# Routing normalisation of the second attention moved from VectorE to GpSimd for tiles 0 to 13

## The chip, the cores and the metric

One core of a Trainium2 chip runs the whole kernel in one launch. The metric is the device time in microseconds (us). A comparison runs the kernel before and a changed one on the same chip. One execution of each kernel is profiled.

## What is computed

The input `x` has 2 x 1024 tokens of 256 values. Four blocks follow each other, each on a layer norm of `x` and added to `x`: cross attention over 77 context rows (16 heads of 16) with a bias; a mixture of 32 experts, top 4, with a shared expert; a second cross attention with biases and a mask; and a mixture of 8 experts of which each token takes one.

```python
def _layernorm(x, axis=-1, eps=1e-05):
    m = jnp.mean(x, axis=axis, keepdims=True)
    v = jnp.var(x, axis=axis, keepdims=True)
    return (x - m) / jnp.sqrt(v + eps)
...
    x = x + _L0_xattn_ref(_layernorm(x), ctx_1024, fside_1x1xSxS2_0, ...)
    x = x + _L0_ffn_ref(_layernorm(x), ...)
    x = x + _L1_xattn_ref(_layernorm(x), ctx_1024, ctx_1024, mask_BxSxS2_if1, ...)
    x = x + _L1_ffn_ref(_layernorm(x), ...)
```

What matters here lies in the third block and the routing of the fourth: every token's row is normalised once ahead of the second attention (`xn`) and once behind it (`xr`), and the expert is the index of the largest of 8 logits of the second one.

## The kernel before

The 2048 tokens are 16 tiles of 128 rows. Every engine has its own program, written out by hand, and the engines meet in counting semaphores. Each engine runs its instructions in the order written, so a wait holds everything behind it on that engine. There are five stages: first attention with routing, shared expert, 32 experts, second attention with routing, 8 experts.

The second attention (`attention(1)`) is a software pipeline. Step t works on several tiles at once: it normalises tile t + 3 for the attention (`xn`), makes the queries and scores of tile t + 2, the exponentials of tile t + 1, turns P and multiplies by the values for tile t, projects tile t - 1, adds it to `x` and normalises it for the routing (`xr`), and reads the logits of tile t - 2 and its rank in tile t - 3. Steps run from -5. On TensorE, ScalarE and VectorE the last step is 14, and a part written out apart (`last_tile1`) does the rest; there VectorE normalises tiles 14 and 15 itself (`normed`). On GpSimd the steps run to 18.

In one step the engines do this, in the order of their programs:

- VectorE: reading of rank and logits (L1406, L1409); second half of the maxima (L1381); adding the projection to `x` (L1424); two of four combines of expert rows into `x` for tile t + 3 (L1372); statistics and variance for tile t - 1, then for tile t + 3 (L1295, L1300, L1304); from step 6 on the one-hot rows of older tiles (L1763 to L1777); reciprocal and scaling of the attention's result (L1473, L1475); the norm `xr` of tile t - 1 and, after a small sum (L1485), the norm `xn` of tile t + 3, both on L1308; four copies of scores out of PSUM with the mask added (L1502), with the first two combines of tile t + 4 between them; first half of the maxima.
- GpSimd: the reciprocal root of the variance, as a power, for tile t - 1 (L568), then for tile t + 3 (L573); indirect loads ("gathers") of expert rows, five in each of steps -1 to 6, four in steps 7 and 8 and none later (L580); the addition of the output bias to tile t + 2 of `x` (L587).
- ScalarE: evictions of transposes and queries (L665 to L690), 16 exponentials of one head each (L702), evictions of the routing's transposed row and of the result's (L709, L713).
- TensorE: turning of P (L849), logits (L877), output projection (L886), transposes of `xn` (L896), more of P (L849 to L902), query projection (L909), values (L923), scores (L938), transposes of `xr` (L957), transposes of the result (L967).
- SP's queue: `xr` is saved to memory (L444, semaphore `saved`), then the row of `x` (L518), then quarters of the weights of the last stage (L536), which wait for steps of TensorE.

`xr` and `xn` have two buffers each. Before a norm writes `xr[u]`, the program waits until TensorE has transposed and SP's queue has saved what was there two tiles earlier. In the first attention GpSimd also subtracts the maxima, over 1232 columns (L592); at the start it casts a 128 x 128 table (L558).

Of the kernel before, what the change touches and what calls it, by code (L numbers as in the profile page):

```python
# [18 lines left out]
ALU = mybir.AluOpType  # L19
# [7 lines left out]
NT = N // P  # L27
# [33 lines left out]
def need(eng, sem, n):  # L61

    if not isinstance(n, int) or n > 0:
        eng.wait_ge(sem, n)
# [8 lines left out]
def turns(tiles, v, n=4):  # L73

    return (tiles - v + n - 1) // n


def build(nc, A):
    ctx = ExitStack()
    with ctx:  # L80
        def sb(name, shape, dt=F32):
            return ctx.enter_context(nc.sbuf_tensor(name, shape, dt))
# [4 lines left out]
        def cut(region, at, shape, dt=F32):  # L87

            n = int(np.prod(shape))
            words = n if dt in (F32, I32, U32) else (n + 1) // 2  # L90
            v = region[:, at:at + words]
            if dt != F32:
                v = v.bitcast(dt)
            if len(shape) > 1:
                names = "abcd"[:len(shape)]
                v = v.rearrange(f"p ({' '.join(names)}) -> p {' '.join(names)}",
                                **dict(zip(names, shape)))
            return v, at + words
# [31 lines left out]
        x, _ = cut(X, 0, (NT, D))  # L130
# [99 lines left out]
        xn = [sb(f"xn{i}", [P, D]) for i in range(2)]  # L230
        xr = [sb(f"xr{i}", [P, D]) for i in range(2)]
# [7 lines left out]
        mv = sb("mv", [P, 4, 2])  # L239
        ve = sb("ve", [P, 4])  # L240
        rstd = sb("rstd", [P, 4])
# [63 lines left out]
        def phase_barrier(eng, k):  # L305

            eng.drain().then_inc(phase_end, 1)  # L307
            eng.wait_ge(phase_end, 5 * k)
# [37 lines left out]
        RT, RTL = Sems("rt", saved=2), [Sems("rt0"), Sems("rt1")]  # L346
# [24 lines left out]
        def par(j, n=2):  # L371

            return (place[0] + j) % n

        def attention_steps(step, last=NT + 2):

            for t in range(-5, last + 1):
                place[0] = t % 2
                step(t)

        def rows_asked(t):

            if t < -5:
                return 0
            ahead = TOPK * (t + 6) if t < -1 else TOPK * 4 + (TOPK + 1) * (t + 2)
            return min(NT * TOPK, ahead, TOPK * (t + NYG + 4))
# [36 lines left out]
        def on(t, j, tiles=NT):  # L423

            return not isinstance(t, int) or 0 <= t + j < tiles
# [126 lines left out]
        @block.gpsimd  # L552
        def _(pool):
            pool.memset(ones16[:, :], 1.0).then_inc(ones_set, 1)
            tri_f = chosen[:, 0:2 * P // E0, :].rearrange("p t e -> p (t e)").bitcast(F32)
            pool.dma_start(tri_f, A["tri"]).then_inc(tri_in, 16)
            pool.wait_ge(tri_in, 16)
            nc.gpsimd.tensor_copy(tri[:, :], tri_f)  # L558

            def attention(l):  # L560
                T, TL = AT, ATL[l]

                def step(t):
                    n = t + NT * l
                    if on(t, -1):
                        pool.wait_ge(RT["ve"], n)
                        u = 2 + par(-1)
                        pool.tensor_tensor(rstd[:, u:u + 1], ve[:, u:u + 1], neg_half[:, :],  # L568
                                           ALU.pow).then_inc(RT["rstd"], 1)
                    if on(t, 3):  # L570
                        pool.wait_ge(T["ve"], n + 4)
                        u = par(3)
                        pool.tensor_tensor(rstd[:, u:u + 1], ve[:, u:u + 1], neg_half[:, :],  # L573
                                           ALU.pow).then_inc(T["rstd"], 1)
                    if l == 1:
                        for a in range(rows_asked(t - 1), rows_asked(t)):
                            i, j = a // TOPK, a % TOPK
                            if j == 0:
                                need(pool, TL["x_comb"], i - NYG + 1)
                            pool.indirect_dma_start(  # L580
                                yg[:, (i % NYG) * TOPK + j, :], None, y_d,
                                bass.IndirectOffsetOnAxis(slot[:, a:a + 1], 0)).then_inc(TL["gath"][i % NYG], 16)
                    if l == 1 and on(t, 2):
                        if t == -2:
                            pool.wait_ge(bo_in, 16)
                        pool.wait_ge(T["xn"], n + 3)
                        pool.tensor_tensor(x[:, t + 2, :], x[:, t + 2, :], bo_b, ALU.add).then_inc(TL["x_bias"], 1)  # L587
                    if l == 0 and on(t, 2):
                        u = par(2)
                        pool.wait_ge(T["mx"], 2 * n + 6)  # L590
                        s3 = sc[u].rearrange("p (h k) -> p h k", h=H)
                        pool.tensor_tensor(s3, s3, mx[u][:, :].unsqueeze(2).to_broadcast([P, H, S2]),  # L592
                                           ALU.subtract).then_inc(T["sub"], 1)

                attention_steps(step)

            pool.wait_ge(ctx_in, 16 * 3)
            attention(0)

            for u in range(2):  # L600
                pool.wait_ge(RT["saved"][u], 16 * NT // 2)
            pool.wait_ge(R0["idx_all"], 1)
            for i in range(TILES0):
                need(pool, EX[0]["xt_mm"], i - NXG + 1)
                pool.indirect_dma_start(xg0[i % NXG], None, xn_d[0], bass.IndirectOffsetOnAxis(idx_all[:, i:i + 1], 0)  # L605
                                        ).then_inc(EX[0]["gath"][i % NXG], 16)
            phase_barrier(pool, 1)
            attention(1)

            X1, last_row = EX[1], pool.snap(N - 1)  # L610
            for u in range(2):
                pool.wait_ge(RT["saved"][u], 16 * NT)
            pool.wait_ge(R1S["x_saved"], 16 * NT)
            pool.wait_ge(R0["idx_all"], 2)

            def gather(dst, src, i, landed_on):
                pool.indirect_dma_start(dst, None, src, bass.IndirectOffsetOnAxis(idx_all[:, i:i + 1], 0),
                                        bounds_check=last_row, oob_is_err=False).then_inc(landed_on, 16)

            def rows(i):  # L620
                need(pool, X1["xt_mm"], i - 3)
                gather(xg1[i % 4], xn_d[1], i, X1["gath"][i % 4])

            def residual(i):
                need(pool, X1["y2"], i - 1)
                gather(x3g[i % 2], x3_d, i, X1["gath3"][i % 2])

            def results(i):
                pool.wait_ge(X1["y2"], i + 1)
                pool.indirect_dma_start(A["out"], bass.IndirectOffsetOnAxis(idx_all[:, i:i + 1], 0), y1[i % 2], None,  # L630
                                        bounds_check=last_row, oob_is_err=False).then_inc(X1["out"][i % 4], 16)

            for s in range(-4, TILES1):
                if on(s, 4, TILES1):
                    rows(s + 4)
                if on(s, 1, TILES1):
                    residual(s + 1)
                if on(s, 0, TILES1):
                    results(s)
            for v in range(4):  # L640
                pool.wait_ge(X1["out"][v], 16 * turns(TILES1, v))
            phase_barrier(pool, 2)
# [647 lines left out]
        def _(dve):  # L1290
# [15 lines left out]
            def layer_norm(R, dst, t, n, u):  # L1306
                dve.wait_ge(R["rstd"], n + 1)
                dve.tensor_scalar(dst[:, :], x[:, bass.ds(t, 1), :].rearrange("p a n -> p (a n)"),  # L1308
                                  mv[:, u, 0:1], rstd[:, u:u + 1], ALU.subtract, ALU.mult).then_inc(R["xn"], 1)
# [40 lines left out]
            def attention(l):  # L1350
# [33 lines left out]
                def step(t):  # L1384


                    n = t + NT * l
# [82 lines left out]
                    if on(t, 0):  # L1470
# [4 lines left out]
                        dve.tensor_tensor(o_sb[:, :].rearrange("p (h d) -> p h d", h=H), o3[:, :, 0:DH],  # L1475
                                          rs[:, :].unsqueeze(2).to_broadcast([P, H, DH]),
                                          ALU.mult).then_inc(T["on"], 1)
                    if on(t, -1):
                        u = par(-1)
                        need(dve, RT["xt_mm"], n - 2)  # L1480
                        need(dve, RT["saved"][u], 16 * ((n - 1) // 2))
                        layer_norm(RT, xr[u], t - 1, n - 1, 2 + u)
# [4 lines left out]
                    if on(t, 3):  # L1487
                        u = par(3)
                        need(dve, T["xt_mm"], n + 2)
                        layer_norm(T, xn[u], t + 3, n + 3, u)  # L1490
                    if on(t, 2):
                        u = par(2)
# [474 lines left out]
```

## Time and profile before

| what | value |
|---|---|
| median of 3 runs | 792.7 us (792.34 to 795.69) |
| profiled execution, its own time | 789.84 us |
| its span | 788.0 us |
| TensorE busy | 726.0 us (92%) |
| VectorE busy | 451.6 us (57%) |
| ScalarE busy | 321.9 us (41%) |
| GpSimd busy | 306.8 us (39%) |
| mean granted clock of TensorE | 0.982 of full speed |
| steps 2 to 12 of the second attention (471.95 to 572.14) | 100.19 us |

The span is that of the trace, from its first to its last instruction; the execution's own time holds 1.8 us more. PE is TensorE's matmul, PEld its weight load, DVE is VectorE, ACT ScalarE, POOL GpSimd, SP the engine that issues most transfers. An "L" with a number is the line of the kernel. Times in the rows are us from the start of the span unless marked ns. An instruction's duration overlaps the start of the next one on its engine somewhat, so the chain of waits gives it a little less.

### The profile page before, as it was taken

What the parts mean: (1) busy time and instruction counts of PE and PEld (TensorE: products, weight loads), DVE (VectorE), ACT (ScalarE), POOL (GpSimd) and SP (SyncE); (2) the same over time, 40 slices, a digit from 0 to 9 for tenths busy, and PEclk for the clock granted to TensorE, in tenths of its full rate; (3) what the DMA queues carried; (4) which work ended last, traced back from release to release, by engine and by line L of the source; (5) the groups of instructions that cost most, each with busy time, mean ns of one, the idle gap of its engine ahead of it and who ended that gap; (6) DMA issues with size and microseconds to landing.
All of it is one profiled execution on the core that took longest, in us unless ns stands there. A gap on an engine that the chain in (4) does not pass through costs nothing.

```text
span 788.0 us, 15429 instructions
## 1 busy us (share of the span) xinstructions
PE 726.0 (92%) x4587; PEld 590.1 (75%) x4597; DVE 451.6 (57%) x1653; ACT 321.9 (41%) x998; POOL 306.8 (39%) x331
## 2 busy tenths in 40 slices
PE   8799999999999899999995789988896999999994
PEld 4678888756666688888883377777784999999993
DVE  2788989554985544333332699999965223233231
ACT  1345555422222255555552377777761222212210
POOL 1243434200001455555541787764102344344421
PEclk9999999999999999999998799999999999999997
DMA  7523433330000455555594335765531655655530
GB/s 207 180 94 102 147 102 121 114 128 20 21 15 12 99 161 161 162 162 162 150 138 107 92 101 165 222 196 171 142 104 43 194 178 176 197 182 167 201 129 5
DMA packets 64181, 103.05 MB, mean 131 GB/s; under 512 B 20145, under 2 KB 42113, under 8 KB 63860
## 3 DMA queue, kind: packets, MB, share of 16 engines
q1 hardware_dynamic: 52852, 72.88, 29.4%
q0 software_dynamic: 10976, 27.22, 14.3%
q10 hardware_dynamic: 288, 2.10, 0.7%
q8 instruction: 39, 0.64, 0.3%
q14 instruction: 26, 0.21, 0.1%
HBM read 82.83 MB, written 22.07 MB: 133 GB/s over the span
## 4 chain that ended last, share of the span: by engine, by line
PE 68%; DVE 19%; DMA 4%; issue 3%; ACT 2%; POOL 2%; SPq 0%; DVEq 0%; POOLq 0%; ACTq 0%
PE bank L1266 10%; PE bank L1281 10%; PE bank L1212 9%; PE bank L1137 7%; PE bank L923 6%; DVE U L1502 5%; PE bank L1225 5%; PE bank L1184 4%; DVE mx L1381 3%; PE bank L909 3%; DVE X L1372 2%; PE bank L1203 2%; PE bank L808 2%; DMA expert_out<-U 2%; PE bank L849 2%
## 5 line engine op out<-in xcount | busy, mean ns | idle before, releaser
L605 POOL DMA_INDIRECT U<-normed,idx_all x95 | 90.3, 950 | 159.7 <-DVE idx_all L1756 92.2
L1212 PE MATMUL bank<-R,U 128*128 x380 | 98.3, 381 | 0.0
L1266 PE MATMUL bank<-X,R 128*128 128x128 f32 x736 | 86.0, 275 | 0.0
L1266 PEld LDWEIGHTS bank<-X,R 128*128 128x128 f32 x736 | 84.1, 192 | 0.1
L1281 PE MATMUL bank<-R,X 128*128 (+1 forms) x368 | 83.1, 380 | 0.0
L580 POOL DMA_INDIRECT R<-expert_out,slot x64 | 61.9, 967 | 35.9 <-SPq L307 18.4
L1861 DVE TENSOR_TENSOR U<-U,bank 128x128 f32<-128x128 f32 x95 | 27.3, 287 | 84.1 <-ACT U L767 83.9
L1281 PEld LDWEIGHTS bank<-R,X 128*128 128x128 f32 x368 | 68.4, 191 | 8.2
L1212 PEld LDWEIGHTS bank<-R,U 128*128 128x128 f32 x380 | 64.9, 191 | 5.4 <-issue 0.2
L702 ACT ACTIVATE U<-U,mx 128x77 f32<-128x77 f32 x256 | 65.5, 351 | 0.1
L592 POOL TENSOR_TENSOR U<-U,mx 128x1232 f32<-128x1232 f32 x16 | 36.0, 2248 | 73.5 <-DVE mx L1381 73.5
L1890 DVE TENSOR_SCALAR X<-bank,U 128x128 f32<-128x128 f32 x92 | 25.9, 344 | 60.5 <-PE bank L1266 43.2
L1137 PE MATMUL bank<-R,xT 128*128 128x512 f32 x128 | 60.1, 594 | 0.0
L630 POOL DMA_INDIRECT out<-U,idx_all x23 | 23.6, 1027 | 89.7 <-DVE U L1901 84.9
L1225 PE MATMUL bank<-R,U 128*128 x190 | 56.9, 382 | 0.0
L763 ACT ACTIVATE U<-bank 128x128 f32<-128x128 f32 x95 | 26.3, 277 | 59.7 <-PE bank L1219 59.7
L1381 DVE TENSOR_REDUCE mx<-U 128x8 f32<-128x616 f32 x64 | 49.6, 781 | 0.0
L849 PE MATMUL bank<-ident,U 128*128 128x128 f32 x248 | 39.4, 283 | 10.9 <-ACT U L702 7.7
L784 ACT ACTIVATE X<-bank 128x256 f32<-128x256 f32 x23 | 8.8, 383 | 93.0 <-PE bank L1255 93.0
L568 POOL TENSOR_TENSOR rstd<-ve,neg_half 128x1 f32<-128x1 f32 x32 | 18.1, 565 | 73.7 <-DVE ve L1304 73.7
L759 ACT ACTIVATE U<-bank 128x256 f32<-128x256 f32 x95 | 36.4, 383 | 21.4 <-PE bank L1203 21.4
L808 PE MATMUL bank<-ones 128*128 128x512 bf16 x115 | 31.6, 426 | 12.3 <-DMA R<-expert_out,slot 10.7
(241 smaller groups left out, 1518.2 us busy)
## 6 DMA issues: line engine op xcount, KB each, us to landing
R<-in_w SPq DMA_DIRECT2D x21, 1024.0 KB
R<-in_w SPq DMA_DIRECT2D x40, 256.0 KB, 3.0
R<-in_gu SPq DMA_DIRECT2D x8, 1024.0 KB, 6.7
expert_out<-U SPq DMA_DIRECT2D x48, 128.0 KB
expert_out<-xr SPq DMA_DIRECT2D x47, 128.0 KB
normed<-xr SPq DMA_DIRECT2D x32, 128.0 KB, 3.0
R<-in_down SPq DMA_DIRECT2D x8, 512.0 KB, 3.8
x<-X SPq DMA_DIRECT2D x16, 128.0 KB, 3.0
```

Of the source, the lines that this page charges most:

```text
L580: pool.indirect_dma_start(yg[:, (i % NYG) * TOPK + j, :], None, y_d, bass.IndirectOffsetOnAxis(slot[:, a:a + 1], 0)).then_inc(TL["gath"][i ...
L605: pool.indirect_dma_start(xg0[i % NXG], None, xn_d[0], bass.IndirectOffsetOnAxis(idx_all[:, i:i + 1], 0)).then_inc(EX[0]["gath"][i % NXG], 16)
L702: ins = act.activation(sc[u][:, h * S2:(h + 1) * S2], sc[u][:, h * S2:(h + 1) * S2], ACT.Exp, bias=mx[u][:, h:h + 1])
L808: pe.matmul(bank[b][:, :], ones16[:, :], ones16[:, 0:1].to_broadcast([P, 512]), start=True, stop=True)
L849: mm = pe.transpose(bank[5 + g][:, (c % 4) * P:(c % 4 + 1) * P], sc[u][:, c * P:(c + 1) * P], ident[:, :])
L923: mm = pe.matmul(bank[7][:, HEAD0[c] * VC:HEAD0[c] * VC + cols], pT[0:rows, c, :], vbd[l][0:rows, batch(t, 0) * PC + c, 0:cols], start=(c ...
L1137: mm = pe.matmul(bank[2 * v + a][:, :], xT[:, c, :], sgu_w[:, c, a * FS:(a + 1) * FS], start=(c == 0), stop=(c == KC - 1))
L1212: mm = pe.matmul(bank[2 + u][:, 0:2 * F0], xgT0[u][:, c, :], gu_w[:, c, bass.ds(e, 1), :].rearrange("p a n -> p (a n)"), start=(c == 0), s ...
L1225: pe.matmul(bank[6 + u][:, 0:D], hT0[u], down_w[:, bass.ds(e, 1), :].rearrange("p a n -> p (a n)"), start=True, stop=True).then_inc(X0["dn ...
L1266: mm = pe.matmul(bank[1 + 2 * v + f // 4][:, (f % 4) * P:(f % 4 + 1) * P], w1_of[v][:, c, f * P:(f + 1) * P], xgT1[v][:, c, :], start=(c = ...
L1281: mm = pe.matmul(bank[6 + u][:, 0:D], hT1[u][:, c, :], w2_w[:, bass.ds(e, 1), c, :].rearrange("p a n -> p (a n)"), start=(c == 0), stop=(c ...
L1381: dve.tensor_reduce(mx[u][:, 8 * g:8 * g + 8], s3[:, 8 * g:8 * g + 8, :], AX.X, ALU.max, negate=(l == 1)).then_inc(T["mx"], 1)
```

## The change

In the steps 1 to 14 of the second attention GpSimd, behind its power for tile t - 1, waits for the two conditions of the `xr` buffer and for its own power, and then writes `xr` itself. VectorE leaves the norm out there. `xr` counts the same semaphore (`xn` of the routing), for which TensorE's transposes and the save on SP's queue wait.

```diff
@@ attention(l) on GpSimd, step(t)
                         u = 2 + par(-1)
                         pool.tensor_tensor(rstd[:, u:u + 1], ve[:, u:u + 1], neg_half[:, :],
                                            ALU.pow).then_inc(RT["rstd"], 1)
+                        if l == 1 and t < NT - 1:
+                            need(pool, RT["xt_mm"], n - 2)
+                            need(pool, RT["saved"][par(-1)], 16 * ((n - 1) // 2))
+                            pool.wait_ge(RT["rstd"], n)
+                            pool.tensor_scalar(xr[par(-1)][:, :], x[:, t - 1, :], mv[:, u, 0:1], rstd[:, u:u + 1],
+                                               ALU.subtract, ALU.mult).then_inc(RT["xn"], 1)
                     if on(t, 3):
                         pool.wait_ge(T["ve"], n + 4)
@@ attention(l) on VectorE, step(t)
-                    if on(t, -1):
+                    if on(t, -1) and (l == 0 or t >= NT - 1):
                         u = par(-1)
                         need(dve, RT["xt_mm"], n - 2)
                         need(dve, RT["saved"][u], 16 * ((n - 1) // 2))
                         layer_norm(RT, xr[u], t - 1, n - 1, 2 + u)
```

## Rows read from the trace of the kernel before

**Rows 1.** The page: busy us of each engine (share of the span) and its instructions.
```profile
PE 726.0 (92%) x4587; PEld 590.1 (75%) x4597; DVE 451.6 (57%) x1653; ACT 321.9 (41%) x998; POOL 306.8 (39%) x331
```
**Rows 2.** Windows, steps 2 to 12: start:end, length, busy of each engine, clock, DMA, GB/s.
```profile
489.83:498.76 8.93, 8.15 (x62) 6.79 (x63) 8.16 (x32) 7.04 (x25) 6.88 (x9) 1.00 0.76 226
...
563.43:572.14 8.71, 7.99 (x62) 6.93 (x63) 8.27 (x33) 7.04 (x25) 1.82 (x3) 1.00 0.53 139
sum 100.19, PE 89.77 PEld 74.78 DVE 95.96 ACT 77.51 POOL 55.08; mean PE 8.16 PEld 6.80 DVE 8.72 ACT 7.05 POOL 5.01
```
**Rows 3.** Chain of waits, step 4: start us, us, engine, tile and line.
```profile
489.83 0.44 PE bank L896 x2
...
494.10 0.27 DVE rs L1473
...
495.20 0.32 DVE xn L1308
...
498.76 0.44 PE bank L896 x2
```
**Rows 4.** Timeline of GpSimd, step 4: start us, us, instruction, idle before and its releaser.
```profile
493.41 0.56 POOL L568 TENSOR_TENSOR rstd<-ve,neg_half 128x1 f32<-128x1 f32 x1 [0.43 <-DVE ve L1304]
...
501.11 0.74 POOL L587 TENSOR_TENSOR X<-X,U 128x256 f32<-128x256 f32 x1
502.28 0.56 POOL L568 TENSOR_TENSOR rstd<-ve,neg_half 128x1 f32<-128x1 f32 x1 [0.43 <-DVE ve L1304]
```
**Rows 5.** Timeline of VectorE, steps 4 and 5.
```profile
494.73 0.40 DVE L1308 TENSOR_SCALAR xr<-X,mv,rstd 128x256 f32<-128x256 f32 x1
...
495.12 0.40 DVE L1308 TENSOR_SCALAR xn<-X,mv,rstd 128x256 f32<-128x256 f32 x1
...
495.83 0.47 DVE L1372 SCALAR_TENSOR_TENSOR X<-R,wgt,X 128x256 f32<-128x256 f32 x1
...
504.05 0.59 DVE L1308 TENSOR_SCALAR xn<-X,mv,rstd 128x256 f32<-128x256 f32 x1
```
**Rows 6.** Single lines, whole run: ns least/median/most, first and last start; L573's last: who waited.
```profile
L1308 DVE TENSOR_SCALAR xr<-X,mv,rstd x32: 402/403/933, 44.2 to 596.5; 128x256 f32<-128x256 f32 x32
...
L587 POOL TENSOR_TENSOR X<-X,U x16: 713/736/980, 449.8 to 574.4; 128x256 f32<-128x256 f32 x16
...
L592 POOL TENSOR_TENSOR U<-U,mx x16: 2246/2249/2249, 25.2 to 143.9; 128x1232 f32<-128x1232 f32 x16
...
L558 POOL CAST tri<-chosen x1: 283/283/283, 6.0 to 6.0; 128x128 bf16<-128x128 f32 x1
...
L573 POOL TENSOR_TENSOR rstd<-ve,neg_half x32: 542/547/612, 6.4 to 567.4; 128x1 f32<-128x1 f32 x32
...
  DVE xn L1308: 8.1, 7
```
**Rows 7.** Chain of waits behind the loop: a power and the norm that it releases.
```profile
592.36 0.63 POOL rstd L568
...
593.12 0.43 DVE xr L1308
```
**Rows 8.** Timelines of VectorE and GpSimd in steps 3, 7, 9 and 10.
```profile
482.48 1.15 DVE L1372 SCALAR_TENSOR_TENSOR X<-R,wgt,X 128x256 f32<-128x256 f32 x1
...
482.60 0.74 POOL L587 TENSOR_TENSOR X<-X,U 128x256 f32<-128x256 f32 x1
...
521.80 0.63 POOL L568 TENSOR_TENSOR rstd<-ve,neg_half 128x1 f32<-128x1 f32 x1 [1.62 <-DVE ve L1304]
...
523.26 0.41 DVE L1308 TENSOR_SCALAR xn<-X,mv,rstd 128x256 f32<-128x256 f32 x1
...
540.88 0.93 DVE L1308 TENSOR_SCALAR xr<-X,mv,rstd 128x256 f32<-128x256 f32 x1
...
540.95 0.71 POOL L587 TENSOR_TENSOR X<-X,U 128x256 f32<-128x256 f32 x1
...
548.81 0.55 POOL L568 TENSOR_TENSOR rstd<-ve,neg_half 128x1 f32<-128x1 f32 x1 [7.15 <-DVE ve L1304]
...
550.82 0.41 DVE L1308 TENSOR_SCALAR xn<-X,mv,rstd 128x256 f32<-128x256 f32 x1
```

## The prediction

> **What bounds the kernel now.** I read the page first: TensorE is busy 726.0 of 788.0 us, GpSimd 306.8 [rows 1], but these are averages over five stages, and the change touches one, the second attention. There GpSimd is no idle engine. So the next view is the table of stretches, cut at each start of the queries' transposes (L896), steps 2 to 12 of the second attention [rows 2]. They take 100.19 us, 8.71 to 9.73 each. In step 4 (489.83 to 498.76, 8.93 us) TensorE is busy 8.15, VectorE 8.16, GpSimd 6.88.
>
> The chain of waits says what closes the loop [rows 3]: transposes at 489.83, projections and values on TensorE, reciprocal at 494.10, routing norm `xr` at 494.73 [rows 5], attention norm `xn` at 495.20, copies, maxima and the reading of the logits (L1409) on VectorE, transposes again at 498.76. The norm that moves lies on this loop. A second loop stands close behind: transposes, projection, 16 exponentials on ScalarE, transposes of P, output projection, next transposes. It alone governs the last stretch, 8.71 us [rows 2]. Between 8.93 and 8.71 lies all that a quicker VectorE can get in a typical step: 0.22 us, not the 0.32 that the norm occupies.
>
> GpSimd's rows [rows 4] show a third loop: power for `xr` at 493.41 (released by the variance, L1304), power for `xn` behind it, five gathers in some 6.6 us (1.3 each), bias add at 501.11, and then only 0.43 us of waiting before the next power at 502.28. VectorE starts `xn` at 495.12 and 504.05 [rows 5].
>
> **The change, part by part.** Steps 1 to 14 are concerned; tiles 14 and 15 are normalised behind the loop as before.
>
> Removed from VectorE: 14 norms of 402 to 933 ns, median 403 [rows 6], of which the chain counts 0.32 for one (`xn`, the same operation [rows 3]), as the rest overlaps the next instruction. Added on GpSimd: 14 norms plus a wait on its own power. Call both together C. Nothing in the trace is that instruction. GpSimd's two-input operation takes 736 ns for 256 columns and 2249 ns for 1232 [rows 6]: 1.55 ns a column over a fixed 0.34 us. Its cast of 128 columns takes 283 ns [rows 6]. The norm has the shape of the first, one streamed input like the second, two ALU operations and two scalar columns. Bounds: 0.28 below, 0.74 above if one stream costs no more than two; twice the latter, 1.47, if the two operations are made in two passes. I take 0.60, nearest to the row of the same shape. The wait: a power releases VectorE's norm after 0.13 us (592.36 + 0.63 to 593.12) [rows 7]; a wait on the own engine should be no dearer, and I take 0.10. So C = 0.70, ends 0.38 and 1.57.
> The Trainium skill (GPSIMD Engine Reference, Elementwise — side-by-side cycle accounting) puts a simple body at 1.03 cycles an element, an estimated 0.22 us for 256 at 1.2 GHz beside the dispatch; with the fixed part above C would come to some 0.66 and the sum would be 0.5 us lower; no row here shows a one-input operation of this width.
>
> What is queued behind it: on GpSimd the power for `xn` (L573), which VectorE waits for. So `xn` can't start before the first power + 0.55 + C + 0.54 + 0.11. The 0.55 and 0.54 are the two powers, of 547 ns as a rule [rows 6]. With C = 0.70 that is 1.90 us behind the first power, or 1.98 where that power takes 0.63 [rows 8]. From now on I compare this with today's distance:
> - Step 1: GpSimd runs late already and `xn` waits for it (it is one of 7 waits for L573 in the whole run, 8.1 us [rows 6]): all of C, +0.70.
> - Steps 2 to 5: today 1.93, 1.23, 1.71, 1.77 (step 4: 493.41 to 495.12 [rows 4, 5]; the others read in the same way): 0, +0.67, +0.19, +0.13.
> - Step 6, where VectorE makes more one-hots in between: today 2.02, -0.10.
> - Steps 7 and 8: today 1.46 (521.80 to 523.26 [rows 8]): +0.50 each.
> - Step 9: today 1.99, because `xr` (0.93 from 540.88) stood blocked by the bias add at 540.95 [rows 8]. Now the bias add, which has no gathers ahead of it any more, starts as soon as the power for `xn` ends, and `xn` itself is blocked in the same way: +0.50.
> - Steps 10 to 12: today 2.01, 1.96, 1.96 (548.81 to 550.82 [rows 8]). Release comes about as now, but the bias add holds `xn` to about 2.7 us behind the power, where it now ends at 2.3: +0.40 each. The delay of step 12 isn't paid, as the loop over ScalarE governs from there, in the last stretch of [rows 2].
> Sum of the additions: 0.70 + 0 + 0.67 + 0.19 + 0.13 - 0.10 + 1.00 + 0.50 + 0.80 = +3.9 us.
>
> Given back: the collisions of the bias add with VectorE's combines (L1372). At 482.48 a combine took 1.15 us instead of 0.47, while the bias add ran from 482.60 [rows 8, 5]. They cost 0.68 in step 3, 0.68 in step 6 and 0.83 in step 7. GpSimd's chain gets longer by C, so the bias add of steps 2, 5 and 6 starts about 8.0 us behind its first power (today 7.3 there, 7.7 in step 4 [rows 4]; plus 0.70), some 0.9 us ahead of the next power, when the combines are over: -2.2 us. In steps 8 and 9, with four gathers, it arrives 1.3 us earlier and still collides.
> The Trainium skill (SBUF — State Buffer, SBUF: two separate sides) calls the port pair that the two engines share an exclusive lock, held for a whole instruction; the 933 and 1150 ns agree with it. By that rule the loser waits in full wherever they meet, and it is also what puts `xn` behind the bias add.
>
> Costed at nothing: TensorE's transposes of `xr` (L957) come behind the scores; `xr` would be there 1.35 us behind the power (0.55 + 0.70 + 0.10), at 494.8, before the 495.13 of now (494.73 + 0.40); if it were late, ScalarE's exponentials cover it by over 1 us. The save on SP's queue follows the same count and must land two steps (18 us) later. The two new waits on GpSimd, for transposes and saves of two tiles back, are long met; were they not, gathers would queue behind them. Steps 13 and 14: no `xn` is left, and exponentials govern.
>
> Total: +3.9 - 2.2 = **+1.7 us**. The profiled execution took 789.84 (span 788.0) [rows 1] and would go to 791.5; it lies 2.9 under the median of the three runs, 792.7, so I predict 794.4.
>
> **The rivals.**
> 1. Slower: the norm on GpSimd is dear. The loop of step 4 becomes 502.28 - 495.12 + 0.55 + 0.54 + 0.11 + C = 8.36 + C us; from C = 0.6 it is over today's 8.93, and each further 0.1 costs 1.2 us over twelve steps. From C = 0.9 the sum passes +4.0. At C = 1.1 it is 1.7 + 4.8 = +6.5, or 799.2; at the upper end, 1.57, +12, or 804.8. For: two operations, scalar columns, an engine whose one-column power takes 0.55. Against: the bias add with two full inputs takes 0.74. Chance 0.17.
> 2. The collisions stay, because the bias add is pushed to another combine or to `xn`: +3.9, 796.6. For: there are two combines behind the copies and two later ones to hit. Against: the places worked out above. Chance 0.15.
> 3. Faster: GpSimd is quick (C near 0.4), so VectorE's relief decides and each step falls to ScalarE's loop: 11 x 8.71 = 95.8 against 100.19, -4.4, or 788.3. Against: it needs all collisions gone and steps 7 to 9, where `xn` has only 1.46 us today, faster than 0.55 + 0.38 + 0.54 + 0.11 = 1.58 allows. Chance 0.08; its likelier part, with some of that, is -1.8.
> That the norm stays on VectorE can't be: the loop there ends at step 14, below the condition's bound.
>
> **How the numbers follow.** The forecast has 0.60, with +1.7. Its own range is -1.8 (C = 0.38, collisions gone) to +4. About 0.5% (4.0 us) is what a measurement can tell from no change. Slower by more: rival 1 (0.17) and a good third of rival 2 (0.06), 0.23. Faster by more: 0.05. Within: 0.72. The range, from 790.5 to 799.2, takes in the lower end of C and rival 1 up to C = 1.1, and leaves some 0.2 out.
>
> **What would show it.** A GpSimd norm x14 of about 0.6 us behind the first power; `xn` starting about 1.9 us behind that power, released by L573 instead of by VectorE's own order; VectorE's gap ahead of `xn` in steps 3 to 8; combines back at 0.47 in steps 3, 6, 7; `xn` about 0.9 us long in steps 9 to 12; stretches of some 9.1 us in steps 3 to 6 and 9.3 in 10 to 12. Wrong if the norm takes over 0.8 us or under 0.4, if `xn` still follows VectorE's own order, or if the collisions stand where they did.

## The result, and the profile after

The changed kernel takes 805.8 us as a median of 10 runs (802.5 to 810.1), the kernel before 793.7 in the same comparison: a ratio of 1.0147, with a 95% interval of 1.0117 to 1.0178, or 11.7 us more (9.3 to 14.1). I had forecast 794.4 and a range up to 799.2. The direction of the forecast was right, its size far off. About 0.5 us of the difference lies outside the trace: an execution's own time is 2.3 us longer than its span in the changed kernel and 1.8 before; why, no run shows.

First the page of the changed kernel. Lines behind the change are six higher than before: L1308 is now L1314 and L573 is L579; the new norm is L574.

```profile
span 807.7 us, 15429 instructions
...
PE 735.5 (91%) x4587; PEld 597.1 (74%) x4597; DVE 448.6 (56%) x1639; ACT 322.4 (40%) x998; POOL 324.6 (40%) x345
```

GpSimd has 17.8 us more work in 14 more instructions [rows 1], VectorE 14 instructions less. The single line of the new norm (ns: least, median, most) says what each costs:

```profile
L574 POOL TENSOR_SCALAR xr<-X,mv,rstd x14: 1223/1225/1346, 472.1 to 598.9; 128x256 f32<-128x256 f32 x14
its engine sat idle before it (us, times) until:
  POOL rstd L568: 2.9, 14
```

It is 1.22 us, twice what I had taken, and the idle time between its own power and the norm is 0.20 instead of 0.10 (2.9 us over 14). So C, the term of the prediction for norm and wait together, is 1.42.

The windows of steps 2 to 12, cut as in [rows 2] at the starts of the queries' transposes (columns as there):

```profile
487.61:497.57 9.96, 8.22 (x63) 6.79 (x63) 8.03 (x31) 7.05 (x25) 7.92 (x9) 1.00 0.49 148
497.57:507.53 9.96, 8.22 (x62) 6.78 (x63) 8.03 (x31) 7.05 (x25) 7.93 (x9) 1.00 0.69 192
...
547.78:558.29 10.51, 8.22 (x62) 6.78 (x62) 9.14 (x34) 7.05 (x25) 5.00 (x6) 1.00 0.64 186
...
578.37:587.59 9.22, 8.21 (x62) 6.77 (x62) 7.79 (x32) 7.04 (x25) 3.06 (x4) 1.00 0.45 128
sum 109.99, PE 90.43 PEld 74.60 DVE 93.02 ACT 77.52 POOL 69.51; mean PE 8.22 PEld 6.78 DVE 8.46 ACT 7.05 POOL 6.32
```

109.99 us against 100.19 [rows 2]: 9.8 us of the loss lie here, though every engine has idle time in every stretch. The chain of waits in step 4 shows whose turn it is:

```profile
501.25 0.57 POOL rstd L568
...
502.02 1.23 POOL xr L574
503.24 0.54 POOL rstd L579
...
503.88 0.41 DVE xn L1314
```

In the chain before, VectorE went from its own `xr` straight to `xn` [rows 3, 5]. Now the chain runs through GpSimd: power, norm, second power, and only then `xn`, 2.63 us behind the first power (501.25 to 503.88), where it was 1.71 [rows 4, 5]. That is 0.55 + 1.42 + 0.54 + 0.11, the sum of the prediction with the measured C. The waits of the same stretch (who waited for what: us, times, longest) name it as well, a wait that isn't in that view of the kernel before:

```profile
DVE xn L1314 <- POOL rstd L579: 12.9, 11, 1.3
```

The two profiled spans differ by 19.7 us, more than the two kernels do. TensorE's clock accounts for one part. From the last turning of P in the changed trace on, this row covers the work that took 10.58 us at full clock before (586.38 to 596.96):

```profile
601.91:616.57 14.66, 13.13 (x77) 11.03 (x78) 7.83 (x48) 2.17 (x7) 1.18 (x2) 0.65 0.06 20
```

That is 4.1 us of this one execution. Another 4.2 us had been lost ahead of the second attention (its first gather starts at 433.2 instead of 428.9), in stages that the change doesn't touch. So I read the change from steps 2 to 12, where the clock was 1.00 in both traces, and from the timed runs. The rest of the 11.7 us can be found as well: in step 1 `xn` stands 2.67 us behind the first power instead of 1.26, 1.4 us more, which is all of C; from the end of step 12 to the last turning of P both take the same (14.32 and 14.24 us); and 0.5 us lies outside the span.

### The profile page after: what moved, and what is told of

Same layout as the page of the kernel before. It is cut to its first block, busy times and chain, and to the rows that moved or that the text cites. A ratio compares the mean times of both kernels' runs of the same rounds, so it can differ in the third digit from the quotient of the medians.

```text
span 807.7 us, 15429 instructions
## 1 busy us (share of the span) xinstructions
PE 735.5 (91%) x4587; PEld 597.1 (74%) x4597; DVE 448.6 (56%) x1639; ACT 322.4 (40%) x998; POOL 324.6 (40%) x345
## 4 chain that ended last, share of the span: by engine, by line
PE 63%; DVE 19%; POOL 6%; DMA 5%; issue 3%; ACT 2%; SPq 0%; DVEq 0%; POOLq 0%; ACTq 0%
PE bank L1272 10%; PE bank L1287 10%; PE bank L1218 9%; PE bank L1143 7%; DVE U L1508 5%; PE bank L1231 5%; PE bank L929 4%; PE bank L1190 3%; DVE mx L1387 3%; DVE X L1378 3%; PE bank L1209 2%; POOL R L586 2%; POOL xr L574 2%; DMA expert_out<-U 2%; PE bank L915 2%
## 5 line engine op out<-in xcount | busy, mean ns | idle before, releaser
L671 ACT ACTIVATE U<-bank 128x512 f32<-128x512 f32 x62 | 37.1, 598 | 14.1 <-PE bank L855 11.9
```

What stands on the lines that cost most here:

```text
L671: act.activation(pT[:, 4 * g:4 * g + 4, :].rearrange("p c n -> p (c n)"), bank[5 + g][:, :], ACT.Copy).then_inc(T["pt"], 1)
```

## The experiments

My theory after the result: the loop of a middle step runs from the variance over GpSimd's power, norm and second power to `xn`; each us of C is a us per step, in whatever steps, and VectorE's relief is lost in its wait. Rivals: GpSimd's total load beside the gathers; the SBUF port that it shares with VectorE; a cost of the instruction by itself, whatever its length. Each kernel below was timed against the kernel before.

| run | ratio, 95% interval | steps 3 to 5, us each | steps 10 and 11, us each |
|---|---|---|---|
| before | 1 | 8.93, 8.93, 9.11 | 9.03, 8.96 |
| changed | 1.0147, 1.0117 to 1.0178 | 9.96, 9.96, 9.97 | 10.07, 10.01 |
| norm behind the second power | 1.0011, 0.9995 to 1.0027 | 9.31, 9.31, 9.30 | 9.16, 9.16 |
| norm on both engines | 1.0137, 1.0117 to 1.0157 | 9.85 to 9.86 | 10.01, 9.95 |
| 128 columns | 1.0092, 1.0063 to 1.0122 | 9.53, 9.53, 9.52 | 9.66, 9.59 |
| 64 columns | 1.0075, 1.0047 to 1.0103 | 9.30, 9.32, 9.31 | 9.43, 9.37 |
| 1 column | 1.0049, 1.0025 to 1.0072 | 9.12, 9.13, 9.13 | 9.23, 9.18 |
| ahead, steps 9 to 14 only | 1.0058, 1.0033 to 1.0083 | 9.18, 8.93, 9.11 | 10.06, 10.01 |
| behind, steps 7 to 14 only | 0.9995, 0.9971 to 1.0020 | 9.09, 8.94, 9.11 | 9.16, 9.16 |
| bias add moved, norms on VectorE | 0.9975, 0.9952 to 0.9998 | 8.94, 8.96, 8.96 | 9.03, 8.93 |
| bias add moved, norm behind in 7 to 14 | 0.9974, 0.9954 to 0.9995 | 8.95, 8.96, 8.96 | 8.72, 8.71 |

The steps' lengths are distances between the starts of the queries' transposes in the one profiled execution of each kernel.

**The price alone.** Operations on scratch tiles, added to the kernel before where GpSimd is idle:

```diff
+            for _ in range(3):
+                after(pool.tensor_copy(scr2[:, 0:256], scr[:, 0:256]))
+                after(pool.tensor_scalar(scr2[:, 0:256], scr[:, 0:256], 0.5, None, ALU.mult))
+                after(pool.tensor_scalar(scr2[:, 0:256], scr[:, 0:256], scr[:, 0:1], None, ALU.subtract))
+                after(pool.tensor_scalar(scr2[:, 0:256], scr[:, 0:256], 0.5, 2.0, ALU.subtract, ALU.mult))
+                after(pool.tensor_scalar(scr2[:, 0:1], scr[:, 0:1], scr[:, 0:1], scr[:, 1:2], ALU.subtract, ALU.mult))
...
+                after(pool.tensor_scalar(scr2[:, 0:256], scr[:, 0:256], scr[:, 0:1], scr[:, 1:2], ALU.subtract, ALU.mult))
+                after(pool.tensor_tensor(scr2[:, 0:128], scr[:, 0:128], scr[:, 128:256], ALU.add))
```

> The kernel before, with 27 small operations on scratch tiles added on GpSimd behind the first attention, where it is otherwise idle, each waiting for the one ahead. It measures the disputed price alone. In the changed kernel the norm took 1.22 us. If the two ALU operations are two passes, one operation over 256 columns takes some 0.6 to 0.7 us and two take 1.2. If the scalar columns are dear, immediates make it cheap: 0.5 against 1.2 us. If it is a fixed cost, one column takes about 1 us. If it goes by the column, 128 columns take 0.7 and one column 0.3. The wait on the own engine should show as 0.20 us each time.

The views of the single lines, in the order of the program: copy; one operation with an immediate; one with a scalar column; two with immediates; then two with scalar columns over 1, 128 and 256 columns; and a sum of two tiles over 128.

```profile
L613 POOL COPY scr<-scr x3: 396/398/398, 161.8 to 179.4; 128x256 f32<-128x256 f32 x3
...
L614 POOL TENSOR_SCALAR scr<-scr x3: 861/863/885, 162.3 to 179.9; 128x256 f32<-128x256 f32 x3
...
L615 POOL TENSOR_SCALAR scr<-scr x3: 924/927/2887, 163.3 to 180.8; 128x256 f32<-128x256 f32 x3
...
L616 POOL TENSOR_SCALAR scr<-scr x3: 1102/1112/1535, 164.3 to 181.8; 128x256 f32<-128x256 f32 x3
...
L617 POOL TENSOR_SCALAR scr<-scr x3: 389/392/392, 165.5 to 183.0; 128x1 f32<-128x1 f32 x3
...
L618 POOL TENSOR_SCALAR scr<-scr x3: 800/801/812, 166.0 to 183.5; 128x128 f32<-128x128 f32 x3
...
L619 POOL TENSOR_SCALAR scr<-scr x3: 1222/1222/1223, 166.9 to 184.4; 128x256 f32<-128x256 f32 x3
...
L620 POOL TENSOR_TENSOR scr<-scr x3: 454/457/460, 168.2 to 185.7; 128x128 f32<-128x128 f32 x3
```

None of the simple answers fits alone. The norm has 0.39 us for one column and 3.25 ns for every further one: (1222 - 392) / 255. It goes by the column, as one of the expected cases said, but dearer than two streamed inputs: 128 columns take 801 ns with one input and two scalars, and 457 with two inputs. A second ALU operation adds 0.25 us (863 to 1112), not a second pass; a scalar column instead of an immediate adds 0.06 to 0.11. The waits on its own engine were 0.07 to 0.11 us here, not the 0.20 of the changed kernel. The norm on both engines, below, says more of that.
The Trainium skill (GPSIMD Engine Reference, Engine selection) says that a one-input operation runs at roughly line rate there; by the copy (398 ns) one could think so, by the norm (1222 ns for the same 256 columns) the runs disagree, and the measurement decides.

**The order turned round.** The norm stands behind the second power:

```diff
-                        if l == 1 and t < NT - 1:
...
                     if on(t, 3):
                         pool.wait_ge(T["ve"], n + 4)
                         u = par(3)
                         pool.tensor_tensor(rstd[:, u:u + 1], ve[:, u:u + 1], neg_half[:, :],
                                            ALU.pow).then_inc(T["rstd"], 1)
+                    if l == 1 and on(t, -1) and t < NT - 1:
+                        u = 2 + par(-1)
...
+                        pool.tensor_scalar(xr[par(-1)][:, :], x[:, t - 1, :], mv[:, u, 0:1], rstd[:, u:u + 1],
+                                           ALU.subtract, ALU.mult).then_inc(RT["xn"], 1)
```

> The changed kernel, with GpSimd's norm behind the power for xn instead of ahead of it, so that xn no longer waits for it by a semaphore. If the order alone is the cause (the power for xn queued behind the norm), the loop is relieved of 1.4 us; what is left is GpSimd's own 9.4 us or so in the steps with five gathers: about 795 to 797 us. If the port that GpSimd and VectorE share decides, xn is now started early but is blocked until GpSimd's norm ends, about 2.7 us behind the first power instead of 2.96: 0.27 us a step less than the changed kernel, about 802.5 us, and the trace shows xn 1.3 us long.

The same 14 norms of 1.22 us now cost 0.9 us (-0.4 to 2.1), 10.8 less than in the changed kernel. The order theory holds, and a little too well: I had expected 795 to 797 us, and the median was 793.0 beside 792.2 before. In steps 3 to 5 GpSimd is the bound, as said (9.3 us a step; its timeline has no idle time ahead of the first power there), and steps 7 and 8 are shorter than before. The port theory falls as the cause of the loss: in step 8 `xn` starts and ends inside GpSimd's norm, at its usual 0.40 us; in steps 1 to 5 and 7 it takes 0.58 and in step 6 0.74, but nowhere the 1.3 us of that theory. GpSimd's timeline and VectorE's:

```profile
533.42 0.63 POOL L568 TENSOR_TENSOR rstd<-ve,neg_half 128x1 f32<-128x1 f32 x1 [0.43 <-DVE ve L1311]
534.04 0.54 POOL L573 TENSOR_TENSOR rstd<-ve,neg_half 128x1 f32<-128x1 f32 x1
534.58 1.22 POOL L580 TENSOR_SCALAR xr<-X,mv,rstd 128x256 f32<-128x256 f32 x1
```
```profile
535.06 0.40 DVE L1315 TENSOR_SCALAR xn<-X,mv,rstd 128x256 f32<-128x256 f32 x1
...
544.57 1.01 DVE L1379 SCALAR_TENSOR_TENSOR X<-R,wgt,X 128x256 f32<-128x256 f32 x1
```

The last row is a combine in step 9, beside the bias add (544.58 to 545.30 on GpSimd), and it is blocked.

**The norm on both engines.** VectorE keeps its norm; GpSimd makes the same one into a scratch tile. It waits for its own power, but not for the transposes and the save that free the `xr` buffer, so it has one wait where the changed kernel has three:

```diff
+                        if l == 1 and t < NT - 1:
+                            pool.wait_ge(RT["rstd"], n)
+                            pool.tensor_scalar(scr2[:, :], x[:, t - 1, :], mv[:, u, 0:1], rstd[:, u:u + 1],
+                                               ALU.subtract, ALU.mult)
```

> VectorE makes all its norms as before, and GpSimd makes the same norm besides, into a scratch tile at the place where the changed kernel has it: the cost of GpSimd's instruction without any relief of VectorE. My theory: the relief lies in VectorE's wait for the power and is worth nothing, so this runs like the changed kernel, 805 to 807 us. Rival: the relief of 0.32 us a step was real and part of the result, so this is 3.5 to 4 us slower than the changed kernel, about 809.5.

10.9 us over before (9.3 to 12.4), the changed kernel 11.7. The traces tell more. GpSimd's power and norm in step 4:

```profile
494.22 0.56 POOL L569 TENSOR_TENSOR rstd<-ve,neg_half 128x1 f32<-128x1 f32 x1 [0.44 <-DVE ve L1309]
494.89 1.23 POOL L573 TENSOR_SCALAR scr<-X,mv,rstd 128x256 f32<-128x256 f32 x1
```

The norm starts 0.11 us behind the end of the power (494.78 to 494.89), as in the run of the single prices, where the changed kernel has 0.21 (501.81 to 502.02). So a single wait on the own engine costs the 0.10 that I had predicted. The other 0.10 of the changed kernel goes with the two further waits, the only difference ahead of the instruction. No run has these two alone, and they show no cost where a second power stands between (in the turned order the norm starts as that power ends, 487.93 + 0.54 to 488.47). C is 1.32 here, and the middle steps are 0.11 shorter than in the changed kernel, 9.85 to 9.86. That is the whole difference between the two: the relief of VectorE is worth nothing that can be measured, and the loss is GpSimd's instruction with its waits in that place.

**Fewer columns.** Each kernel is the changed one with `0:c` in the norm's operands, for c = 128, 64 and 1:

```diff
-                            pool.tensor_scalar(xr[par(-1)][:, :], x[:, t - 1, :], mv[:, u, 0:1], rstd[:, u:u + 1],
+                            pool.tensor_scalar(xr[par(-1)][:, 0:D // 2], x[:, t - 1, 0:D // 2], mv[:, u, 0:1], rstd[:, u:u + 1],
```

> The changed kernel with GpSimd normalising only columns 0 to 127; columns 128 to 255 of the routing rows of tiles 0 to 13 are left out and keep old values. My theory: each 0.1 us of GpSimd's norm costs 1.2 us over twelve steps. If the norm falls to 0.72 us, the sum falls by 6 us to about 800; if a fixed cost dominates and it stays above 1.1 us, the time stays at about 805.

> The changed kernel with GpSimd normalising only columns 0 to 63 of the routing rows of tiles 0 to 13; the rest is left out and keeps old values. By the single prices (0.39 us for one column, 0.80 for 128, 1.22 for 256) the norm takes 0.60 us here and C is 0.80 with the 0.20 of the wait. By the law 8.36 + C + 0.17 a middle step should take 9.3 us, and the kernel 3 to 4 us more than before. If the loss did not go by C, it would stay at 11 us.

> The same with only column 0: the instruction, its wait and its place are all there, at C = 0.59. By the law a middle step takes 9.1 us, 0.17 us of it the bias add's collision; with the collisions of before partly gone the kernel comes out within 1.5 us of before. If the queued instruction with its wait costs by itself, whatever its length, it would be 4 us or more slower than before.

C is 0.59, 0.78, 1.00 and 1.42 us for 1, 64, 128 and 256 columns (0.39, 0.58, 0.80, 1.22, plus 0.20). The middle steps take 9.13, 9.31, 9.53 and 9.96: 8.54 + C, within 0.02. The norm on both engines is a fifth point, 9.86 at 1.32. This line is what shows the loop. It lies 0.18 above my formula of 8.36 + C, for the reason given under the collisions. As for the whole kernel, the half came out as expected (7.3 us over before). The two others missed: 6.0 us (3.7 to 8.2) instead of 3 to 4, and 3.9 (2.0 to 5.7) instead of within 1.5. Over steps 2 to 12 their traces show 2.8 and 1.0 us more than before (103.03 and 101.16 against 100.19), and C in step 1 adds 0.8 and 0.6. Another 0.5 us lies outside the span, as in the changed kernel. Most of what is left, 1.9 and 1.8 us, goes with TensorE's clock. The timed executions of the two had mean granted clocks of 0.973 and 0.974, those of the kernel before in the same comparison 0.976, and over the 70 executions of the kernel before beside these experiments a mean clock lower by 0.001 goes with a span longer by about 0.5 us (787.5 us at 0.984, 795.4 at 0.970). That makes an estimated 1.6 and 1.1 us. Whether the clock was lower by chance or by the change, no run shows. Step 1 can't be read from a single trace, as it takes 10.9 and 10.5 us in these, 9.7 before, and 12.0, with the clock at 0.72 of full speed, in a kernel whose step 1 is as before.

**Only late, at the changed place.** The norm on GpSimd in steps 9 to 14, where no gathers are left, otherwise on VectorE:

```diff
-                        if l == 1 and t < NT - 1:
+                        if l == 1 and 9 <= t < NT - 1:
...
-                    if on(t, -1) and (l == 0 or t >= NT - 1):
+                    if on(t, -1) and (l == 0 or t < 9 or t >= NT - 1):
```

> The changed kernel with the norm on GpSimd only in steps 9 to 14, where no gathers are left; in steps 1 to 8 VectorE makes it as before. My theory: the queued power costs in every step up to 12, gathers or not. The stretches from step 8 on became 0.97, 1.04, 1.05 and 0.51 us longer in the changed kernel, so this is 3 to 4 us slower than before. Rival: what costs is GpSimd's time beside the gathers, then it is equal to before.

4.6 us over before (2.6 to 6.6), in steps in which GpSimd is busy under half the time. The windows, the first still with VectorE's norm, the others with GpSimd's:

```profile
530.45:539.47 9.02, 8.20 (x63) 6.79 (x63) 8.95 (x35) 7.05 (x25) 5.75 (x7) 1.00 0.69 203
539.47:550.08 10.61, 8.22 (x63) 6.78 (x63) 9.23 (x34) 7.05 (x25) 4.77 (x6) 1.00 0.66 190
550.08:560.14 10.06, 8.22 (x62) 6.78 (x62) 8.96 (x38) 7.04 (x25) 3.11 (x4) 1.00 0.46 132
```

GpSimd is busy 3.11 us of 10.06, and yet the step is longer by 1.0. Its load isn't the cause.

**The bias add moved, and two versions built on it.** In the kernel before, from step 1 on:

```diff
+                            if t >= 1:
+                                pool.wait_ge(T["mx"], 2 * (n + 2) + 1)
+                            pool.tensor_tensor(x[:, t + 2, :], x[:, t + 2, :], bo_b, ALU.add).then_inc(TL["x_bias"], 1)
...
                         for a in range(lo, hi):
+                            if a == (lo + 3 if t >= 1 else lo + 4):
+                                bias_add()
```

> The kernel before, norms on VectorE, with only GpSimd's bias add moved: in steps 1 to 13 it waits for the first maxima of the step and stands behind the third gather, so that it meets VectorE's reductions and not its combines. The collisions are worth 0.68, 0.68, 0.83, 0.54, 0.55 and 0.53 us in steps 3 and 6 to 9, 3.8 us in all, of which the loop over ScalarE (8.71 us a step) leaves about 2.5 to 3. Expected: 2.5 us faster than before; if the long combines have another cause than the bias add, no difference.

> The norm on GpSimd behind the power for xn, only in steps 7 to 14, with the bias add moved as well. Steps 1 to 6 stay with VectorE, since GpSimd was the bound there (9.3 us a step when it took the norm behind the power). Expected: steps 7 to 12 fall to the loop over ScalarE, 8.7 to 8.8 us; about 3.5 us faster than before, 1 us of it beyond the bias add alone.

> As the run above without the bias add moved: norm on GpSimd behind the power for xn in steps 7 to 14 only. In the run with the norm behind in all steps the stretches from step 7 on were 8.91, 8.79, 9.34, 9.16, 9.16, 8.71 us, against 9.30, 9.00, 9.54, 9.03, 8.96, 8.71 before: 0.5 us faster than before, that is no difference. If moving the order had made all of the steps good, it would be 2 us faster.

The second has both the moved bias add and the norm behind the second power with `7 <= t`; the third has that norm alone. Moving the bias add gains 2.0 us (0.2 to 3.8): the interval only just leaves no change out, but steps 2 to 12 of its trace agree, with 98.49 us against 100.19. It needs no norm on GpSimd. Step 9 takes 8.93 us, as this window shows, where it took 9.54 before, and in steps 2 to 12 no combine takes over 0.48 us:

```profile
539.99:548.92 8.93, 8.15 (x62) 6.78 (x62) 8.49 (x35) 7.05 (x25) 2.84 (x5) 1.00 0.64 188
```

With the late norms besides, steps 7 to 12 fall to 8.65 to 8.92 us, about the length that the loop over ScalarE allows, and steps 2 to 12 take 97.30, 1.2 less than with the bias add alone. The whole is 2.1 us faster than before (0.4 to 3.6) where I had expected 3.5, and the timed runs can't tell it from the bias add alone. The late norms alone make no difference, as expected.

## Why the prediction was wrong, point by point

- **The loop and the queued power: right.** The step "what is queued behind it" named the second power and `xn` behind it. The chain of the changed kernel runs that way, and the turned order, the double norm and the four lengths show that this is where the time goes.
- **C: mis-sized, and this is the step that failed.** I took 0.60 + 0.10 = 0.70 "nearest to the row of the same shape", and limited the plausible value by "one stream costs no more than two". Measured: 1.22 + 0.20 = 1.42, and so the forecast's own sign of being wrong, a norm over 0.8 us, came true. The rows that I extrapolated from are another instruction; even the two-input sum of half the width is cheaper than the norm of half the width. Nor did they lie on one line: the subtraction over 1232 columns takes one maximum for many columns, and the sum of two full tiles costs 2.2 ns a column (457 and 736 ns for 128 and 256), not 1.55. Of the 0.20 for the wait, 0.10 is the one on the own power, as predicted. The other 0.10 goes with the two waits for transposes and saves, which I had costed at nothing because they are long met; over twelve steps that makes an estimated 1.2 us of the 8.6 that C was short. The upper end, 1.47 for the norm, was in the text but given 0.17 together with everything over 0.9.
- **The sum with the right C.** 1.7 + 12 x 0.72 = 10.3 us, against 11.7 (9.3 to 14.1) measured. The single steps agree less well than the total. By the list of additions with the measured C and the collisions given back, step 12 is put at nothing but became 0.51 us longer (9.22 against 8.71): with this C its loop is no longer covered by the one over ScalarE. Steps 2, 3, 6 and 7 lost 0.3 to 0.4 us more than listed, by the collisions of the next point; step 9 lost 0.25 less. The prediction left step 12 out of its list and counted it among the twelve steps of rival 1; with C = 0.70 the two hardly differ.
- **The collisions: half right.** The combines are back at 0.47 us in steps 3, 6 and 7, as worked out, and in steps 8 and 9 they still collide (0.63 and 0.79 in step 8), so the -2.2 has its ground. But the bias add has not left VectorE's way: 0.9 us ahead of the next power stands the rank's place, a one-column instruction (L1458, before L1452) that also reads two tiles. In steps 3 to 7 it takes 0.44 or 0.45 us in the timeline, against 0.28 in step 5 before and 0.13 undisturbed. The 0.16 us against step 5 are nearly all of the difference between 8.54 and 8.36. In steps 3, 6 and 7, where it was undisturbed before, it is 0.31 us longer, and in step 2 a comparison over eight columns (L1466, L1460 before) is caught in the same way, 0.67 us instead of 0.31. The list of additions lacked both. In the chain of step 4:

```profile
500.49 0.36 DVE slot L1458
```

- **`xn` blocked by the bias add in steps 9 to 12: right.** It takes 0.73 to 0.74 us there, as in this row of step 10, against 0.41:

```profile
564.39 0.73 DVE L1314 TENSOR_SCALAR xn<-X,mv,rstd 128x256 f32<-128x256 f32 x1 [0.96 <-POOL rstd L579]
```

- **The relief and the things costed at nothing.** Nothing came of the relief in the changed kernel. TensorE's transposes of `xr` did wait for GpSimd (2.8 us over 8 times in steps 2 to 12, against 1.5 over 3 for VectorE before), but while `xn` was late anyway; with the norm even later, in the turned order, the kernel lost next to nothing. The two new waits for transposes and saves were met throughout; the 0.10 us that goes with them is counted in C.
- **The rivals.** Rival 1 is what happened: with C = 1.42 it gives 803 us, inside what I had written for it, and outside my range, which I had cut at C = 1.1.

## What to carry to other kernels

A price that no row shows must be bounded by what the instruction is, not by its shape: here a tensor-with-scalars operation on GpSimd cost 1.7 times a two-input one of the same size, so the range has to reach to the dear end. Before work moves to an engine that is idle most of the time, find the small instruction of that engine on which the loop hangs and put the work behind it: the same norms cost 11.7 us ahead of a 0.55 us power and 0.9 behind it. And look which large instruction there reads two tiles; moving it off VectorE's two-input instructions gained 2.0 us (0.2 to 3.8), and no placing of the norm alone gained anything.

## What the runs showed of the hardware

- GpSimd's operation of a tensor with scalars: 0.39 us and 3.25 ns a column with two operations, against 398 ns for a copy of 256 columns.
- A wait of GpSimd on its own last instruction: 0.07 to 0.11 us by itself, 0.20 with two further waits written ahead of it.
- GpSimd's bias add, which reads two tiles, blocks VectorE's combine (two tiles, 1.01 instead of 0.47 us), its one-column place (0.45 against 0.13) and its norm `xn` (one tile, 0.74 instead of 0.41). GpSimd's norm, which reads one tile, left VectorE's norm at 0.40 us in step 8, and at 0.58 in steps 4 and 5, though it ran on for 0.3 us or more behind it. The Trainium skill (SBUF — State Buffer, SBUF: two separate sides) describes an exclusive lock that whichever comes first, a GpSimd instruction or a VectorE one that needs the shared port, holds for its whole length. The times beside the bias add agree roughly, as each of the three ends 0.02 to 0.28 us behind it; the 0.40 and 0.58 us beside the norm don't, if `xn` needs that port, as its 0.74 us beside the bias add suggests.
- TensorE's clock fell in some executions, in the same work in which it stayed up in others. In the changed trace it was at 1.00 up to 603 and near 0.50, the lower of its two levels (1.2 GHz), from 606 to 615, behind a stretch with TensorE busy 2.31 of 3 us and one of 3.00:

```profile
600.00:603.00 3.00, 2.31 (x20) 1.95 (x19) 1.92 (x11) 2.79 (x11) 0.07 (x1) 1.00 0.28 90
603.00:606.00 3.00, 3.00 (x25) 3.00 (x25) 1.56 (x11) 0.52 (x3) 0.00 (x0) 0.79 0.00 0
606.00:609.00 3.00, 2.43 (x8) 1.60 (x8) 1.77 (x9) 0.39 (x1) 0.00 (x0) 0.50 0.00 0
```

Both kernels have executions with a lower mean clock, and both are slower in them: spans of 787.5 us at 0.984 to 795.4 at 0.970 before, and of 800.2 at 0.982 to 807.7 at 0.969 changed. So the change doesn't bring it about alone. What brings it about stayed open.
